# Attention's rotation, the order of scatters and folds, and the arithmetic of the experts' down product

**Profile.** One profiled execution on the slowest core, in us unless ns is written; L12 is line 12 of the kernel. 1 busy time (PEld: TensorE's weight loads), 2 busy tenths in 40 slices (PEclk: granted clock), 3 DMA queues, 4 the chain that ended last, 5 costly groups with the idle time before them and its releaser, 6 DMA issues.

```text
span 3109.3 us, 62400 instructions
## 1 busy us (share of the span) xinstructions
PE 2852.4 (92%) x20432; PEld 2539.9 (82%) x20432; DVE 1827.3 (59%) x5319; ACT 1497.5 (48%) x3736; POOL 2019.5 (65%) x2070
## 2 busy tenths in 40 slices
PE   1899999999999999999999985999999999999997
PEld 0788888888888888888878875989898989888997
DVE  2466766676676766677766753444444545444544
ACT  0455555555555555555555553444443444344433
POOL 2567877777777777777777742555565555555555
PEclk9899999999999999999999997999999999999999
DMA  6354445433444433444433303343333343433343
GB/s 182 131 165 156 152 162 172 146 101 101 114 115 115 108 95 104 115 115 115 110 96 102 84 23 74 54 68 48 68 54 68 47 68 54 67 49 66 54 67 44
DMA packets 205961, 297.49 MB, mean 96 GB/s; under 512 B 88374, under 2 KB 167675, under 8 KB 205874
## 3 DMA queue, kind: packets, MB, share of 16 engines
q1 hardware_dynamic: 82994, 243.82, 27.4%
q0 software_dynamic: 122880, 52.55, 12.0%
HBM read 201.73 MB, written 93.90 MB: 95 GB/s over the span
## 4 chain that ended last, share of the span: by engine, by line
PE 32%; issue 22%; POOL 19%; DMA 14%; DVE 6%; ACT 4%; POOLq 1%; DVEq 1%; SPq 0%; ACTq 0%
DMA out<-arena,who 13%; POOL out L1460 10%; PE bank L861 6%; POOL moe_rows L1281 5%; PE bank L979 3%; PE bank L927 3%; DVE arena L1442 3%; PE bank L952 2%; PE bank L954 2%; PE bank L905 2%; PE bank L1029 2%; POOL rstd L706 2%; PE bank L963 1%; PE bank L852 1%; PE bank L929 1%
## 5 line engine op out<-in xcount | busy, mean ns | idle before, releaser
L1460 POOL DMA_INDIRECT out<-arena,who x320 | 596.1, 1863 | 187.4 <-issue 183.2
L1281 POOL DMA_INDIRECT moe_rows<-row,slot x256 | 293.2, 1145 | 349.0 <-issue 324.8
L570 DVE TENSOR_REDUCE top<-bank 114x2 f32<-114x456 f32 (+1 forms) x576 | 352.9, 622 | 240.9 <-PE bank L921 153.4
L1418 ACT ACTIVATE arena<-bank 128x456 f32<-128x456 f32 x320 | 174.9, 547 | 602.4 <-PE bank L1409 600.8
L685 POOL TENSOR_TENSOR arena<-arena 112x896 f32<-112x896 f32 x192 | 402.2, 2096 | 44.4 <-DMA arena<-in_x 44.4
L1432 PE MATMUL bank<-prob,arena 128*114 128x192 f32 x2560 | 429.3, 326 | 0.0
L1432 PEld LDWEIGHTS bank<-prob,arena 128*114 128x114 f32 x2560 | 412.2, 178 | 0.0
L1424 DVE TENSOR_TENSOR arena<-bank,arena 128x456 f32<-128x456 f32 x320 | 201.5, 630 | 209.3 <-ACT arena L1418 207.3
L1449 POOL TENSOR_TENSOR rms<-rms,minus_half 114x4 f32<-114x4 f32 x82 | 85.3, 1040 | 345.3 <-DVE rms L1347 345.3
L725 POOL TENSOR_TENSOR qk<-rot_c,qk 114x384 fp32r<-114x384 f32 x256 | 253.7, 1014 | 44.4 <-ACT qk L746 44.4
L547 ACT ACTIVATE pieces<-bank 64x456 fp32r<-64x456 f32 x384 | 209.2, 545 | 149.3 <-PE bank L905 147.1
(11 more groups left out here) (167 smaller groups left out, 6971.3 us busy)
## 6 DMA issues: line engine op xcount, KB each, us to landing
arena<-in_x SPq DMA_DIRECT2D x64, 2352.0 KB, 11.6
arena<-moe_rows SPq DMA_DIRECT2D x82, 363.4 KB
moe_rows<-filler SPq DMA_DIRECT2D x20, 1453.5 KB
out<-h SPq DMA_DIRECT2D x64, 171.0 KB
out<-arena,who POOLq DMA_INDIRECT x320, 5.0
arena<-in_w_t SPq DMA_DIRECT2D x9, 512.0 KB, 6.7
arena<-in_w_t SPq DMA_DIRECT2D x18, 256.0 KB, 7.1
moe_rows<-row,slot POOLq DMA_INDIRECT x256, 4.1
```

The source lines that it names most:

```text
L570: nc.vector.tensor_reduce(dst, src, AX.X, ALU.max).then_inc(maxed[k], 1)
L1281: nc.gpsimd.indirect_dma_start(out=moe_rows[0:SLOTS, :], out_offset=bass.IndirectOffsetOnAxis(ap=slot[at.par][:, 2 * t + k:2 * t + k + 1], ...
L1460: nc.gpsimd.indirect_dma_start(out=out[:, :], out_offset=bass.IndirectOffsetOnAxis(ap=who[par][:, s:s + 1], axis=0), in_=ys[par][:, s, :], ...
```

**Timings so far.**

| what | value |
|---|---|
| time, median of 3 | 3135.77 us (3101.86 to 3137.21) |
| the profiled execution's own time; its span | 3111.47 us; 3109.3 us |
| busy share of the span, PE / PEld / DVE / ACT / POOL | 92 / 82 / 59 / 48 / 65% |
| 1000 to 1400 us (first pass), of 400 us: PE, DVE, ACT, POOL busy; granted clock | 373.66, 278.26, 224.70, 304.86; 0.99 |
| 2450 to 2750 us (experts), of 300 us: PE, DVE, ACT, POOL busy; granted clock | 293.28, 143.26, 123.23, 170.76; 1.00 |
| chain that ended last, by engine | PE 32%, issue 22%, POOL 19%, DMA 14%, DVE 6%, ACT 4% |
| chain that ended last, costliest lines | scatter-add's DMA 13%, its issue on POOL (L1460) 10%, PE L861 6%, POOL scatter (L1281) 5% |

**Reference program.**

```python
# rotation of queries and keys, heads of 16
o0 = x0 * c - x1 * s
o1 = x0 * s + x1 * c
...
att = softmax(concat([sink_col, mask(q @ k.T * scale)]))[..., 1:]
h = h + (att @ v) @ W_proj * rezero
...
# experts: each takes the rows of its tokens, cap = 1.25 * 2 * N / 8
z = 2.0 * buf
z = z * rsqrt(mean(z * z) + EPS) * norm_w
g, u = split(z @ w13.T)              # 512 hidden values each
y = buf + (silu(g) * u) @ w2.T
out = sum over the 2 choices of w * y
```

**Change tried.** The rotation's sine product goes back into the PSUM bank that the queries and keys stand in, and VectorE, not GpSimd, adds it to the cosine product; the bank is free for the next product only after that. GpSimd's folds stand together, and the scatter at the end of its step is that of the batch one further back. On TensorE the third score product stands ahead of the turning of the rows, and the first attend product ahead of the first query-key product. In the expert stage, hidden values and down weights are each split in a high and a low part in fp32r, and the down product takes three matmuls for one of float32; the weight pieces of the next expert (now six) are spread over the last two pairs of tiles. The scatter-adds wait for those before them only at an expert's first tile, skip rows beyond the tokens, and VectorE takes the next tile's slot numbers after it has weighed this one.

```diff
             src = bank[6][0:TT, 0:2 * D]
             nc.vector.tensor_tensor(rot_c[:, t, :].rearrange("p (a k) -> p a k", k=8), src.rearrange("p (a k) -> p a k", k=8),
-                                    cos[:, t, :].unsqueeze(1).to_broadcast([TT, 48, 8]), ALU.mult)
-            nc.vector.tensor_tensor(rot_s[:, t, :].rearrange("p (a k) -> p a k", k=16), src.rearrange("p (a k) -> p a k", k=16),
-                                    sin[:, t, :].unsqueeze(1).to_broadcast([TT, 24, 16]), ALU.mult).then_inc(qk_read[t], 1)
+                                    cos[:, t, :].unsqueeze(1).to_broadcast([TT, 48, 8]), ALU.mult).then_inc(qk_crossed, 1)
+            nc.vector.tensor_tensor(src.rearrange("p (a k) -> p a k", k=16), src.rearrange("p (a k) -> p a k", k=16),
+                                    sin[:, t, :].unsqueeze(1).to_broadcast([TT, 24, 16]), ALU.mult).then_inc(qk_crossed, 1)
+            dve.wait_ge(qk_crossed, 4 * at.b + 2 * t + 2)
+            for half in range(2):
+                c, sn = (r.rearrange("p (a s k) -> p a s k", s=2, k=8)[:, :, i, :]
+                         for r, i in ((rot_c[:, t, :], half), (src, 1 - half)))
+                ins = nc.vector.tensor_tensor(c, c, sn, ALU.add)
+            ins.then_inc(qk_rotated[t], 1)
...
-        def add_rotation(pool, at, t):
-
-            pool.wait_ge(qk_read[t], at.b + 1)
-            for half in range(2):
-                c, sn = (r[:, t, :].rearrange("p (a s k) -> p a s k", s=2, k=8)[:, :, i, :]
-                         for r, i in ((rot_c, half), (rot_s, 1 - half)))
-                ins = nc.gpsimd.tensor_tensor(c, c, sn, ALU.add)
-            ins.then_inc(qk_rotated[t], 1)
...
-                pe.wait_ge(qk_read[0], n)
+                pe.wait_ge(qk_rotated[0], n)
...
-            pe.wait_ge(qk_read[1], n)
+            pe.wait_ge(qk_rotated[1], n)
...
-            ring("S1 C1 S2")
+            ring("S1 C1 S2 C2")
             if a:
                 turn_xn(pe, a)
-            ring("C2 S3")
+            ring("S3")
+            if t:
+                attend(pe, t, 0)
             if a:
                 make_qk(pe, a, 0)
-            if t:
-                attend(pe, t, 0)
             ring("C3 S4")
...
+                gone = Batch(half, par, 5) if known is None or 0 <= known - 5 < B else None
                 if a:
                     inverse_std(pool, a, norm1)
                 if p:
@@ -1241,18 +1240,14 @@
                     inverse_std(pool, z, norm2)
                 if p:
                     fold_image(pool, p, 1)
-                if a:
-                    add_rotation(pool, a, 0)
-                if p:
                     fold_image(pool, p, 2)
                 if a:
-                    add_rotation(pool, a, 1)
                     low_parts(pool, a, 0)
                     low_parts(pool, a, 1)
                 if p:
                     spread_patches(pool, p)
-                if z:
-                    scatter_waits(pool, z, fill)
+                if gone:
+                    scatter_waits(pool, gone, fill)
...
+            scatter_waits(pool, Batch((B - 1) // 2, (B - 1) % 2), None)
...
-        WP = 4
-
-        def weight_piece(i):
-
-            return i // 2, slice(HID * (i % 2), HID * (i % 2 + 1))
+        WP = 6
+
+        def weight_piece(par, i):
+
+            if i < 4:
+                c, cols = i // 2, slice(HID * (i % 2), HID * (i % 2 + 1))
+                return w_raw[:, c, cols], w_hi[par][:, c, cols], w_lo[par][:, c, cols], nw[:, c:c + 1]
+            js = slice(2 * (i - 4), 2 * (i - 4) + 2)
+            return w_dn[par][:, js, :], w_dn2[par][:, js, 0, :], w_dn2[par][:, js, 1, :], None
 
         def round_expert(act, e, par, i):
             if i == 0:
@@ -1311,19 +1311,29 @@
                 wait(act, down, TILES * (e - 1))
                 if isinstance(e, int) and e == 0:
                     act.wait_ge(scored_t[8], B)
-            c, cols = weight_piece(i)
-            nc.scalar.activation(w_hi[par][:, c, cols], w_raw[:, c, cols], ACT.Copy, scale=nw[:, c:c + 1]).then_inc(w_rounded, 1)
+            raw, hi, _, scale = weight_piece(par, i)
+            if scale is None:
+                ins = nc.scalar.activation(hi, raw, ACT.Copy)
+            else:
+                ins = nc.scalar.activation(hi, raw, ACT.Copy, scale=scale)
+            ins.then_inc(w_rounded, 1)
 
         def split_expert(dve, e, par, i):
             dve.wait_ge(w_rounded, WP * e + i + 1)
-            c, cols = weight_piece(i)
-            nc.vector.scalar_tensor_tensor(out=w_lo[par][:, c, cols], in0=w_raw[:, c, cols], scalar=nw[:, c:c + 1],
-                                           in1=w_hi[par][:, c, cols].bitcast(fp32), op0=ALU.mult,
-                                           op1=ALU.subtract).then_inc(w_split, 1)
-
-        def piece_of(last, par, j):
-
-            return 2 * par + j - 1 if last and 1 <= j <= 2 else None
+            raw, hi, lo, scale = weight_piece(par, i)
+            if scale is None:
+                ins = nc.vector.tensor_tensor(lo, raw, hi.bitcast(fp32), ALU.subtract)
+            else:
+                ins = nc.vector.scalar_tensor_tensor(out=lo, in0=raw, scalar=scale, in1=hi.bitcast(fp32), op0=ALU.mult,
+                                                     op1=ALU.subtract)
+            ins.then_inc(w_split, 1)
+
+        PIECES = ((0, 1), (2, 3), (4,), (5,))
+
+        def pieces_of(late, par, j):
+
+            mine = PIECES[2 * late + par] if late is not None else ()
+            return mine[j - 2:j - 1] if j >= 2 else ()
...
-            hold(dve, y_weighted, n - 1, held)
+            hold(dve, y_weighted, n, held)
...
         def make_hid(dve, n, j):
             dve.wait_ge(silued, 4 * n + j + 1)
+            nc.vector.tensor_tensor(hid[:, j, :], bank[2 * (j % 2) + 1][:, 0:ROWS], act_g[:, j % 2, :], ALU.mult).then_inc(hid_made, 1)
+
+        def high_hid(act, n, j):
+
+            act.wait_ge(hid_made, 4 * n + j + 1)
             if j == 0:
-                wait(dve, down, n)
-            nc.vector.tensor_tensor(hid[:, j, :], bank[2 * (j % 2) + 1][:, 0:ROWS], act_g[:, j % 2, :], ALU.mult).then_inc(hid_made[j], 1)
+                wait(act, down, n)
+            nc.scalar.activation(hid2[:, j, 0, :], hid[:, j, :], ACT.Copy).then_inc(hid_high, 1)
+
+        def low_hid(dve, n, j):
+
+            dve.wait_ge(hid_high, 4 * n + j + 1)
+            nc.vector.tensor_tensor(hid2[:, j, 1, :], hid[:, j, :], hid2[:, j, 0, :].bitcast(fp32),
+                                    ALU.subtract).then_inc(hid_low, 1)
 
         def expert_down(pe, n, e_par):
             wait(pe, y_weighted, n)
             for j in range(4):
-                pe.wait_ge(hid_made[j], n + 1)
+                pe.wait_ge(hid_low, 4 * n + j + 1)
                 for s in range(SUB):
-
-                    ins = nc.tensor.matmul(bank[6 + s // 2][0:TT, D * (s % 2):D * (s % 2 + 1)], hid[:, j, TT * s:TT * (s + 1)],
-                                           w_dn[e_par][:, j, :], start=(j == 0 and s % 2 == 0), stop=(j == 3),
-                                           skip_group_check=True)
+                    dst = bank[6 + s // 2][0:TT, D * (s % 2):D * (s % 2 + 1)]
+                    at = slice(TT * s, TT * (s + 1))
+                    for part, (h_part, w_part) in enumerate(((0, 0), (0, 1), (1, 0))):
+                        ins = nc.tensor.matmul(dst, hid2[:, j, h_part, at], w_dn2[e_par][:, j, w_part, :],
+                                               start=(j == 0 and s % 2 == 0 and part == 0), stop=(j == 3 and part == 2),
+                                               skip_group_check=True)
             ins.then_inc(down, 1)
...
-        def add_rows(pool, n, par, pair):
-            pool.wait_ge(y_weighted, n + 1)
+        def add_rows(pool, n, par, pair, first):
+
             pool.wait_ge(numbered, n + 1)
-
-            if par:
-                hold(pool, added[0], 16 * SUB * (pair + 1), held)
-            else:
-                hold(pool, added[1], 16 * SUB * pair, held)
+            if first:
+                wait(pool, added[0], 16 * SUB * pair)
+                wait(pool, added[1], 16 * SUB * pair)
+            hold(pool, y_weighted, n + 1, held)
             for s in range(SUB):
                 nc.gpsimd.indirect_dma_start(
                     out=out[:, :], out_offset=bass.IndirectOffsetOnAxis(ap=who[par][:, s:s + 1], axis=0),
-                    in_=ys[par][:, s, :], in_offset=None, bounds_check=TOKENS + ROWS - 1, oob_is_err=True,
+                    in_=ys[par][:, s, :], in_offset=None, bounds_check=TOKENS - 1, oob_is_err=False,
                     compute_op=ALU.add).then_inc(added[par], 16)
...
                 make_hid(dve, n, 0)
                 make_z(dve, n1, par1)
-                for j in range(1, 4):
-                    make_hid(dve, n, j)
-                    piece = piece_of(last, par, j)
-                    if piece is not None:
-                        split_expert(dve, e + 1, 1 - e_par, piece)
```

(114 more changed lines are left out.)

**Effect.** The edit saved 4.3% of the run time.

The changed kernel takes 2992.43 us, median of 4 (2988.11 to 2996.48), beside 3136.49 us for the kernel before, median of 4 (3101.86 to 3137.4). The ratio is 0.957, interval [0.952, 0.963]: faster by 144 us. The two profiled executions lie closer together, because that of the kernel before was one of its quicker ones: spans of 3109.3 and 2994.7 us, 114.6 us apart.

The account below looks back on a forecast made before the run. TensorE was taken to bound both stages; 20 us (down product) + 20 (scatter-adds) + 60 (first pass) made about 100 us off 3135.8. Predicted 3035 us, 8 in 10 between 2975 and 3105.

Parts of the forecast that it names:

- GpSimd's wait for the routing delays TensorE: First pass: scattering the batch one back removes TensorE's 1.36 us wait for turned rows, 64 times, 87 us at most.
- The rotation's hold costs 0.5 us a batch, for want of the attend product between: First pass: second query-key product waits for VectorE's adds, attend product no longer between; perhaps 0.5 us a batch, 32 us.
- Net of the first pass 55 to 60 us: First pass: gain from moved scatters, less the wait for the rotation's adds, leaves 55 to 60 us.
- The rounded down product saves 0.25 us a tile: Expert stage: 48 rounded matmuls take 4.8 us for 5.04, saving 0.25 us a tile, 20 us in all.
- the rival, weight loads that no longer hide: Expert down product: matmuls cost 0.13 us each, 96 us; with first-pass gain eaten, 3215 us; slower by over 2%: 0.07.
- The scatter-adds' loop, another 20 us: Expert stage: overlapping scatter-adds and putting slot numbers last gives back most of TensorE's 2% idle, about 20 us.
- The added copies and subtractions fit: Expert stage: eight added operations, about 4.8 us a tile over ScalarE and VectorE, fit; each busy under half the stage.

Follow-up runs that it names:

- the one experiment that left them in place: Kernel before with only the expert stage's scatter-add and slot-number order changed, rows beyond the tokens skipped, down product in float32: 3082.5 us, ratio 0.989.

**Why the prediction was right, and where it was off.**

The main cause of the gain is the move of the scatters to the batch one further back. Alone, it took the kernel before from 3115.0 to 2997.6 us, 117 us, and so to 5.2 us above the changed kernel. The whole change gave 144 us by the medians, 115 us between the profiled spans. The forecast took 100 us off, to 3035 us, mostly by way of the same causes; the time came out at 2992 us, 43 us below it and inside its range of 2975 to 3105.

- **GpSimd's wait for the routing delays TensorE: right, and the term too small.** The forecast took one row's wait for the turned rows, 1.36 us, times 64 batches: 87 us at most. The waits averaged 1.54 us (67.9 us in 44 batches). With the scatters alone moved, the batch step went from a mean of 27.69 to 25.78 us, which over 63 steps is 120 us. Some 18 us of this is a second cost of the same wait that the forecast left out: the granted clock. The kernel before has nine stretches at 0.5 of full speed between 250 and 1680 us, 30.7 us in all, and the nine batches that met one took 28.9 us for 27.4: 14 us. Two more stretches, at 178 and 205 us, went with steps of 29.1 and 30.4 us. Every kernel with the scatters moved (six of them, the changed one too) has no such stretch between 125 and 1680 us, and the one experiment that left them in place has eight after 250 us. One stretch of the kernel before, TensorE's timeline:

```profile
1003.47 0.37 PE L918 MATMUL bank<-mask_q,ident_r 114*114 114x456 f32 x1
...
1092.40 0.94 PE L852 MATMUL bank<-ident,xn 114*97 114x114 f32 x4 [1.44 <-ACT xn L761]
1093.01 0.71 PE L918 MATMUL bank<-mask_q,ident_r 114*114 114x456 f32 x1
...
1095.24 1.83 PE L861 MATMUL bank<-w_qkv,xn_t 97*114 97x384 f32 x4
```

  After 1.44 us of waiting the 456-column product takes 0.71 us; the same line at 1003.47 in this trace, at full clock, took 0.37. The low level is 1.2 GHz, the high one 2.4. The Trainium skill, "TensorE: Matmul & The Clock Gate", section "What's actually happening", says that a hardware block sets the clock by how busy the engine has lately been; the trace agrees, as the low stretches went with the wait. All nine began within 2 us of transposes that had waited 1.4 to 1.9 us. Other batches waited 1.3 to 1.9 us as well and kept the full clock; what picks the nine is open.

- **The rotation's hold costs 0.5 us a batch, for want of the attend product between: right in mechanism, 32 us forecast, 50 us measured.** The wait itself is 0.63 us; with the scatters in place, rotation and order together raise the batch step from 25.76 to 26.56 us, 0.80 times 63. The adds themselves, 2.37 us a batch on GpSimd, take VectorE 1.40 us, not the 2.3 that the forecast carried over. With TensorE's old order and the rotation on VectorE it is 25.77 us, so the cost is in the two together and neither alone. The new order had nothing left to fill: with the scatters moved, the wait for the turned rows was gone in either order. So the changed kernel gives away some 45 us (3045.8 us against 3000.8 for the first pass with the new and the old order, the expert stage as before). Moving the rotation still has a use: it does without the buffer of the sine product, which with two smaller ones held memory that the change gives up while it adds the halves of the split down product.

- **Net of the first pass 55 to 60 us: 68.5 us between the spans, 69 us with that part alone.** That the net was so near is in part luck: the two mis-sized terms, 87 for 120 and 32 for 50, partly cancelled.

- **The rounded down product saves 0.25 us a tile: 0.21 us by itself.** It takes 4.86 us for 5.07 (the forecast read 5.04 for a tile whose rows give 5.06), so 0.101 us a matmul, where 0.1 was taken and the rival, weight loads that no longer hide, had 0.13. The Trainium skill, "TensorE: Matmul & The Clock Gate", section "LDWEIGHTS (loading the stationary operand)", gives the load's time as its columns over 1.2 GHz, an estimate of 95 ns for 114 columns; the trace agrees in the spacing, 101 ns from one matmul to the next, though the record of one load lasts 180 ns. Another 0.07 and 0.11 us came from next to it, where the transposes lead into the product and the product into the next tile's. The median tile went from 14.21 to 13.83 us when the adds already overlapped. By the mean it is 0.28 us, not 0.39, as the ten longest steps, the third of each expert among them, went from 16.5 to 16.9 us on average.

- **The scatter-adds' loop, another 20 us: 24 us of the stage (33 us of the whole time) when that part was put in alone, but the two terms don't add as the forecast had them.** It held that TensorE bounds both stages and that the loop is about a tile long. For the experts the first half was wrong. In the kernel before only 19 of 80 tiles took TensorE's own 14.2 us; the loop from issuing the adds over their landing, the slot numbers and the weighing to the next adds measured 14.7 us, and the median tile 14.62. With the product rounded and the adds kept in turn, the tile took 14.78 us, 0.16 more than before, and the saving of the product was lost whole. With the slot numbers taken after the weighing and the adds overlapped, TensorE sets the tile again, and a shorter product shows. The stage gained 46 us, where the two terms gave 40.

- **The added copies and subtractions fit: right.** VectorE's busy time in 300 us went from 143.26 to 209.49 us, ScalarE's from 123.23 to 175.72, and with both parts in, TensorE's steps within a tile show no new wait.

What stays open: from the last batch's transposes to the first tile's, the changed kernel lost 4.8 us, 98.7 for 93.9. The last scatter and the two more weight pieces don't account for it: the scatters alone gave 94.2 us there, the changed kernel with the adds in turn 95.2, and the first pass's change alone, without the pieces, 101.4. And the kernel before took 3136 us beside the changed kernel and 3115 and 3113 beside the experiments, while its profiled execution took 3111; how much of the 144 us is its own unsteadiness isn't settled. The parts measured against 3115 us, 69 and 33 us, and the product's 22 (0.28 us a tile by the means of 14.50 and 14.22) make 124 us, close to the 123 us by which the changed kernel lies below 3115.

**What to carry to other kernels.**

A wait on an engine that isn't busy can set the pace through the order of its queue: GpSimd was under 80% busy, but its scatters stood in front of four tiny steps that TensorE needed. Take the data of one round earlier and the wait is gone, for the price of one buffer's longer life. Where two resources hold a loop at nearly the same length, shorten the two together, and test each part alone: here the rounded product gained nothing without the new order of adds and slot numbers, and in the first pass two nearly harmless parts cost 45 to 50 us together. When a bank is held longer by its reader, put independent work of at least that length between the two products that share it.

**What was not expected of the hardware.**

- TensorE's granted clock fell to 0.5 after waits of 1.4 to 1.9 us that came once in 27 us, in an engine that was 93% busy. Nine such stretches cost some 14 us; waits of this length came in every batch, most of them without a fall, and with the waits gone no stretch was left.
- A down product of rounded matmuls also shortens its neighbours: by the median the first quarter of the next tile's up product took 2.09 us for 2.20, and the way from the transposes into the product 0.71 for 0.78, whether or not the adds overlapped.
- Matmuls in the rounded type with a weight load of 114 or 115 columns start, by the median, 0.099 us apart at 114 moving columns, 0.100 at 192 and 0.104 to 0.110 at 228: the number of moving columns hardly matters there.
